# Second attention of a two-layer network: softmax probabilities turned by plain products with the identity

## The chip, the cores and the metric

The kernel runs on one core of a Trainium2 chip. The metric is device time in microseconds for one execution of the whole program. The engines of the core work side by side and meet at semaphores: PE (TensorE, matrix products; PEld in the profile is its loading of the stationary operand), DVE (VectorE), ACT (ScalarE), POOL (GpSimd) and SP (SyncE, which issues transfers).

## What is computed

The reference is a small network on 64 images, each a row of 324 tokens with 128 features (196 image patches and 128 text tokens): patch embedding, a first attention, a first mixture of experts, a second attention over windows, and a second mixture of experts. The change touches the second attention alone. Cut to that:

```python
def _mha(x, w_in, b_in, w_out, b_out):          # x: windows of W = 20 rows, 8 heads
    qkv = x @ w_in.T + b_in
    q, k, v = jnp.split(qkv, 3, axis=-1)
    ...
    scores = jnp.einsum('bqhd,bkhd->bhqk', q, k) / jnp.sqrt(hd)
    attn = jax.nn.softmax(scores, axis=-1)
    out = jnp.einsum('bhqk,bkhd->bqhd', attn, v).reshape(Bn, W, E)
    return out @ w_out.T + b_out
# windows start every HOP = 10 rows; their outputs are added back where they overlap
```

## The kernel before

The network's layers run one after the other, each as a stage with its own programs for the engines. The second attention is `window_attention`. Its program for each engine runs over the 64 images, written out for two images (`images`, with the two halves of the double buffers `u` = 0 and 1) and looped, so PE comes to a jump after every second image. Each image is cut into 32 blocks of 10 rows, and these into NGR = 8 groups of GW = 4 blocks.

For one group `n` PE does four things, in the order in which `one` writes them out:

- `turn` for the group two ahead. It waits for `weighted` (POOL has multiplied the raised scores by the inverse sums, L1300) and turns two tiles of 128x128 probabilities so that keys stand on the partitions. The turned tiles go to the PSUM tile PT. At the end of an image the group two ahead belongs to the next image.
- `attend(n)` (L1365): 16 products of 32x32 tiles with 40 columns, from the turned probabilities `pt` and the values `vb`.
- `values` for the group two ahead (L1359): one product of 128x128 with 128 columns. Its end raises `turned`, on which ACT's `evacuate` waits; ACT then copies PT into `pt` (L1437) and the values into `vb` (L1439) and raises `turned_in`, on which PE waits ahead of the group after next.
- In groups 1, 2 and 3 the scores of the next image (L1345), in all 256 small products of 32x32 tiles with 30 columns.

In group 0 follows the output projection of the image before (`project_out`, L1380). Its result is added by DVE (L1525, L1527, semaphore `z_in`), and PE waits for that ahead of the values of group 1. After group 7 stand the projections of the image after next (`project`, L1331 and L1332, 324 columns each). In what follows, the tail of an image is its groups 4 to 7, which have no scores.

All operands are f32. `pe.transpose` and `pe.matmul` take their operands in the same way here: the probabilities are the stationary operand and the identity `c["ident"]` is the one that moves. The profile lists each pass of PE as one MATMUL with its own LDWEIGHTS.

The probabilities of both parities stand in `pr`, 33 blocks of 32 columns for each of the two alignments, of which a `turn` takes four blocks from either.

Of the kernel before, what the change touches and what calls it, by code (L numbers as in the profile page):

```python
# [42 lines left out]
def wait_for(eng, sem, count):  # L43

    if isinstance(count, int) and count <= 0:
        return
    eng.wait_ge(sem, count)  # L47
# [1146 lines left out]
def window_attention(nc, c, turned_rows):  # L1194
# [12 lines left out]
    GW = 4  # L1207
# [8 lines left out]
    with Scope(nc, "at1") as s:  # L1216
# [9 lines left out]
        pr = [s.sb(f"pr{u}", [P, 2, NB + 1, WP]) for u in range(2)]  # L1226
# [7 lines left out]
        PT = [bank[:, 2 + u, 0:2 * P].rearrange("p (a h x) -> p a h x", a=2, x=16) for u in range(2)]  # L1234
# [15 lines left out]
        def images(eng, one):  # L1250

            one(0, 0)
            one(1, 1)
            with eng.Fori(1, B // 2 - 1) as i:
                for u in range(2):
                    one(2 * i + u, u)
            one(B - 2, 0)
            one(B - 1, 1)

        def exists(b):  # L1260
            return not isinstance(b, int) or 0 <= b < B

        def image(b):
            return turned_rows[:, bass.ds(PAD + b * L, L)]

        @block.sync
        def _(sp):
            for n, t in enumerate((wq, wk, wv, wo)):
                sp.dma_start(t[:, :], c["at1_w"][n, :, :]).then_inc(const_in, 16)
            sp.dma_start(cols[:, :], c["at1_cols"]).then_inc(const_in, 16)  # L1270
# [50 lines left out]
        @block.tensor  # L1321
        def _(pe):
            pe.wait_ge(const_in, 16 * 5)
            pe.wait_ge(cleared, NCLEAR)
            pe.wait_ge(doubled, 2)
            pe.wait_ge(bv_in, 1)
            pe.matmul(bank[:, 4, 0:P], wo[:, :], bv[:, :], start=True, stop=True).then_inc(bias_ps, 1)

            def project(b):
                wait_for(pe, shifted, NS * b)  # L1330
                pe.matmul(bank[:, 0, 0:L], wk[:, :], image(b), start=True, stop=True).then_inc(qk_ps, 1)  # L1331
                pe.matmul(bank[:, 1, 0:L], wq[:, :], image(b), start=True, stop=True).then_inc(qk_ps, 1)  # L1332

            def score_waits(b):
                pe.wait_ge(masked, b + 1)
                pe.wait_ge(k_in, b + 1)
                wait_for(pe, z_in, 2 * (b - 1))

            def score(b, u, n, half):

                for j in range(half * SB // 2, (half + 1) * SB // 2):
                    for r in range(PAIRS):
                        own = slice(WP * r, WP * (r + 1))
                        at = HOP * (n * SB + j)
                        last = pe.matmul(bank[own, n, 3 * HOP * j:3 * HOP * (j + 1)], qm[u][own, n * SB + j, :, :],  # L1345
                                         kx[u][own, at:at + 3 * HOP], start=True, stop=True)
                if half:
                    last.then_inc(scored, 1)

            def turn(b, u, n):  # L1350

                pe.wait_ge(weighted, NS * b + 1 + (GW * (n + 1) >= SB))
                pe.transpose(PT[n % 2][:, 0, :, :], pr[u][:, 0, GW * n + 1:GW * n + 5, :], c["ident"][:, :])  # L1353
                pe.transpose(PT[n % 2][:, 1, :, :], pr[u][:, 1, GW * n:GW * n + 4, :], c["ident"][:, :])

            def values(b, u, n):

                pe.wait_ge(spread, b + 1)
                pe.matmul(V[n % 2], xw[u][:, GW * n:GW * (n + 1), :], wv[:, :], start=True, stop=True).then_inc(turned, 1)  # L1359

            def attend(n):
                for r in range(PAIRS):
                    for w in range(GW):
                        keys = slice(WP * w, WP * (w + 1))
                        last = pe.matmul(bank[WP * r:WP * (r + 1), 4 + w, 4 * HOP * (n % GW):4 * HOP * (n % GW + 1)],  # L1365
                                         vb[n % GW][keys, WP * r:WP * (r + 1)], pt[n % GW][keys, 2 * r:2 * r + 2, :, :],
                                         start=True, stop=True)
                last.then_inc(attended, 1)

            def project_out(b):  # L1370
                pe.wait_ge(joined, 2 * (b + 1))
                if exists(b + 2):
                    pe.wait_ge(k_in, b + 3)
                    pe.wait_ge(q_in, b + 3)
                else:
                    pe.wait_ge(shifted, NS * B)
                    pe.wait_ge(z_in, 2 * b)
                for n in range(2):
                    of = own_o[:, :, 1 - n, :]
                    pe.matmul(Y[n], wo[:, :], of, start=True, stop=True).then_inc(y_ps, 1)  # L1380

            def one(b, u):
                scores = exists(b + 1)
                for n in range(NGR):
                    pe.wait_ge(turned_in, 2 * (NGR * b + n + 1))
                    if n == 0:
                        wait_for(pe, o_in, 4 * b)
                    if n == GW:
                        pe.wait_ge(o_in, 4 * b + 2)
                    ahead = (b, u, n + 2) if n + 2 < NGR else (b + 1, 1 - u, n + 2 - NGR)  # L1390
                    if exists(ahead[0]):
                        turn(*ahead)
                    attend(n)
                    if n == 1 and scores:
                        score_waits(b + 1)
                    if exists(ahead[0]):
                        values(*ahead)
                    for part, half in SCORES.get(n, ()) if scores else ():
                        score(b + 1, 1 - u, part, half)
                    if n == 0 and exists(b - 1):  # L1400
                        project_out(b - 1)
                if exists(b + 2):
                    project(b + 2)

            project(0)
            score_waits(0)
            for k in range(NS):
                for half in range(2):
                    score(0, 0, k, half)
            project(1)  # L1410
            for n in range(2):
                turn(0, 0, n)
                values(0, 0, n)
            images(pe, one)
            project_out(B - 1)
# [954 lines left out]
```

## Time and profile before

| | us |
|---|---|
| median of 3 runs | 4739.81 |
| lowest and highest of them | 4737.41, 4746.02 |
| the profiled execution, whole | 4729.94 |
| span of its trace | 4728.2 |
| mean granted TensorE clock, share of full speed | 0.768 |

The profiled execution is 9.9 us below the median of the runs. The trace gives for each engine when an instruction began, how long it took and what the engine had waited for. The granted clock of PE has two levels, 1.2 and 2.4 GHz, written as 0.5 and 1; a number between them is the mean over a stretch that had both. "Issue" as the reason for an idle stretch means that the profile shows nothing that the engine waited for. The window attention runs from about 1831 to 3231 us of the span.

### The profile page before, as it was taken

The numbers are of one execution on the slowest core, as the hardware profiler recorded it, in microseconds if no ns is written. First come the engines' busy times: TensorE is split into PE (matmuls) and PEld (weight loads), VectorE is DVE, ScalarE is ACT, GpSimd is POOL, SyncE is SP. The second block draws the span as 40 slices with busy tenths as digits, with TensorE's granted clock in tenths as the row PEclk, the third lists the DMA queues.
The fourth block names the chain that finished last, engine by engine and source line by source line (L and its number), as shares of the span: only waits on it lengthen the run. The fifth ranks groups of instructions, "written<-read, shape, count | busy, mean of one in ns | idle before, by whom it ended". The sixth has DMA issues, their size and how long they took to land. (4 is left out here: it accounts for less than half of the span.)

```text
span 4728.2 us, 132690 instructions
## 1 busy us (share of the span) xinstructions
PE 3129.6 (66%) x51577; PEld 2513.4 (53%) x51577; DVE 2299.5 (49%) x5549; ACT 1481.0 (31%) x3576; POOL 1722.5 (36%) x1636
## 2 busy tenths in 40 slices
PE   8699999970079907877877878876413236555554
PEld 8577777760079904555555555555412135444443
DVE  3466666666444475433333333336447899511110
ACT  0255555530034405333333333336100036311111
POOL 0244444404756501222222222220000035588887
PEclk9799999985589955777677776778855566678887
DMA  9400000002122242000000000003540000133333
GB/s 302 170 0 0 0 0 0 0 1 73 53 65 72 67 118 68 4 4 4 4 4 4 4 4 4 4 4 92 165 61 0 0 0 0 28 61 58 58 58 46
DMA packets 228282, 196.40 MB, mean 42 GB/s; under 512 B 70352, under 2 KB 197840, under 8 KB 226480
## 3 DMA queue, kind: packets, MB, share of 16 engines
q1 hardware_dynamic: 154192, 128.84, 9.4%
q0 software_dynamic: 50752, 46.50, 4.9%
q10 hardware_dynamic: 22944, 14.81, 1.1%
q8 instruction: 368, 6.03, 0.5%
q14 instruction: 26, 0.21, 0.0%
HBM read 110.33 MB, written 79.67 MB: 40 GB/s over the span
## 5 line engine op out<-in xcount | busy, mean ns | idle before, releaser
L1300 POOL TENSOR_TENSOR at_pr<-at_pr,at_inv 128x640 f32<-128x640 f32 x128 | 162.4, 1269 | 886.0 <-DVE at_inv L1519 886.0
L1437 ACT ACTIVATE at_pt<-at_bank 128x160 f32<-128x160 f32 x512 | 156.5, 306 | 931.4 <-PE at_bank L1359 931.4
L1359 PE MATMUL at_bank<-at_wv,at_xw 128*128 128x128 f32 x1024 | 334.4, 420 | 45.1 <-DVE wide_turned_rows L1527 44.3
L2173 PE MATMUL ffn_up<-ffn_xt,ffn_wu 128*128 128x324 f32 (+1 forms) x384 | 191.7, 659 | 240.2 <-DVE ffn_xt L2231 192.7
L2142 POOL DMA_INDIRECT out_dram<-ffn_y,ffn_at x192 | 304.7, 1587 | 63.6 <-issue 58.1
L2241 DVE TENSOR_TENSOR ffn_y<-ffn_yps,ffn_x 108x384 f32<-108x384 f32 x64 | 35.7, 557 | 527.4 <-DMA out_dram<-ffn_y,ffn_at 513.2
L1345 PE MATMUL at_bank<-at_kx,at_qm 32*32 32x30 f32 x16384 | 213.8, 202 | 109.5 <-issue 107.3
L1365 PE MATMUL at_bank<-at_pt,at_vb 32*32 32x40 f32 x16384 | 226.1, 240 | 72.8 <-issue 72.5
L1345 PEld LDWEIGHTS at_bank<-at_kx,at_qm 32*32 32x32 f32 x16384 | 183.2, 115 | 143.6 <-issue 119.4
L1365 PEld LDWEIGHTS at_bank<-at_pt,at_vb 32*32 32x32 f32 x16384 | 142.8, 120 | 213.4 <-issue 212.7
L2208 ACT ACTIVATE ffn_hid<-ffn_up,ffn_wu 128x324 f32<-128x324 f32 (+1 forms) x192 | 101.1, 529 | 490.3 <-PE ffn_up L2173 489.8
L1359 PEld LDWEIGHTS at_bank<-at_wv,at_xw 128*128 128x128 f32 x1024 | 209.6, 255 | 84.8 <-issue 51.3
L2173 PEld LDWEIGHTS ffn_up<-ffn_xt,ffn_wu 128*128 128x128 f32 (+1 forms) x384 | 94.0, 262 | 297.0 <-DVE ffn_xt L2231 149.8
L970 POOL DMA_INDIRECT token_out<-ffn_y,ffn_at x176 | 196.0, 1114 | 149.1 <-DVE ffn_y L1052 121.7
L363 POOL TENSOR_TENSOR at_k<-at_k,at_rope 128x256 f32<-128x256 f32 x162 | 114.4, 727 | 372.5 <-ACT at_k L517 372.5
L1986 PE MATMUL list_acc<-list_right,list_left 128*128 128x164 bf16 x1296 | 156.7, 295 | 121.7 <-DVE list_right L1955 121.7
L1515 DVE TENSOR_REDUCE at_sums<-at_pr 128x32 f32<-128x640 f32 x128 | 104.9, 820 | 259.0 <-ACT at_pr L1431 259.0
L457 PE MATMUL at_bank<-at_vb,at_pt 128*128 128x66 f32 x1296 | 181.6, 284 | 69.9 <-ACT at_pt L533 66.6
L2127 POOL DMA_INDIRECT ffn_x<-expert_rows,ffn_at x192 | 195.6, 1019 | 80.1 <-issue 57.6
L1353 PE MATMUL at_bank<-all_ident,at_pr 128*128 128x128 f32 x512 | 189.3, 370 | 43.2 <-issue 38.5
L457 PEld LDWEIGHTS at_bank<-at_vb,at_pt 128*128 128x128 f32 x1296 | 160.1, 194 | 105.3 <-DVE at_on L601 77.6
L1986 PEld LDWEIGHTS list_acc<-list_right,list_left 128*128 128x128 bf16 x1296 | 135.0, 123 | 143.3 <-DVE list_right L1955 104.7
(286 smaller groups left out, 8213.3 us busy)
## 6 DMA issues: line engine op xcount, KB each, us to landing
tok_x<-in_patches_dram SPq DMA_DIRECT2D x98, 384.0 KB, 3.8
sorted_rows<-wide_turned_rows SPq DMA_DIRECT2D x11, 1056.0 KB, 14.3
ffn_x<-sorted_rows SPq DMA_DIRECT2D x88, 132.0 KB, 2.1
add_y<-token_out SPq DMA_DIRECT2D x18, 576.0 KB, 4.2
h_keep<-front_h SPq DMA_DIRECT2D x6, 1728.0 KB, 15.1
out_dram<-back_h ACTq DMA_DIRECT2D x6, 1728.0 KB, 16.0
expert_rows<-lg_xn SPq DMA_DIRECT2D x54, 192.0 KB, 2.1
ffn_wd<-in_ffn_wd_dram SPq DMA_DIRECT2D x32, 192.0 KB, 3.0
```

The source lines that it names most:

```text
L457: last = pe.matmul(AV[:, r, 2 * m:2 * m + 2, :], pt[:, half, r, m, :], vb[:, m, 2 * half + r, :, :], start=True, stop=True)
L970: pool.indirect_dma_start(out=token_out[:, :], out_offset=bass.IndirectOffsetOnAxis(ap=at[c_][r][:, 0:1], axis=0), in_=y[c_][:, r, :], in_ ...
L1300: pool.tensor_tensor(part, part, inv[:, :, j0:j0 + SB].unsqueeze(3).broadcast_to([P, 2, SB, WIN]), ALU.mult).then_inc(weighted, 1)
L1345: last = pe.matmul(bank[own, n, 3 * HOP * j:3 * HOP * (j + 1)], qm[u][own, n * SB + j, :, :], kx[u][own, at:at + 3 * HOP], start=True, sto ...
L1353: pe.transpose(PT[n % 2][:, 0, :, :], pr[u][:, 0, GW * n + 1:GW * n + 5, :], c["ident"][:, :])
L1359: pe.matmul(V[n % 2], xw[u][:, GW * n:GW * (n + 1), :], wv[:, :], start=True, stop=True).then_inc(turned, 1)
L1365: last = pe.matmul(bank[WP * r:WP * (r + 1), 4 + w, 4 * HOP * (n % GW):4 * HOP * (n % GW + 1)], vb[n % GW][keys, WP * r:WP * (r + 1)], pt[ ...
L1437: act.activation(pt[n % GW][:, :, :, :].rearrange("p h a q -> p a h q"), PT[n % 2][:, :, :, 0:HOP], ACT.Copy).then_inc(turned_in, 1)
L1986: last = pe.matmul(acc[:, m, 0:GE * LO], left[u][:, f, m, :, :].rearrange("p a k -> p (a k)"), right[u][:, f, :, GE * m:GE * (m + 1)], sta ...
L2127: pool.indirect_dma_start(out=x[c_][:, r, :], out_offset=None, in_=rows[:, :], in_offset=bass.IndirectOffsetOnAxis(ap=at[c_][r][:, 0:1], a ...
L2142: pool.indirect_dma_start(out=out[:, :], out_offset=bass.IndirectOffsetOnAxis(ap=at[c_][r][:, 0:1], axis=0), in_=y[c_ % 2][:, r, :], in_of ...
L2173: pe.matmul(up[c_ % 2][0:M, m, 0:N], wu[v % 2][:, m * P:m * P + M], xt[c_ % 2][:, :], start=True, stop=True).then_inc(upped, 1)
```

## The change

Both transposes of `turn` become plain products with the identity. The operands, the places in `pr` and PT, the waits ahead and the order of all that surrounds them stay as they are. The two calls are written as a loop over the alignment `a`, so both now carry the line number 1354, and what follows stands one line lower in the changed file.

```diff
             def turn(b, u, n):
 
                 pe.wait_ge(weighted, NS * b + 1 + (GW * (n + 1) >= SB))
-                pe.transpose(PT[n % 2][:, 0, :, :], pr[u][:, 0, GW * n + 1:GW * n + 5, :], c["ident"][:, :])
-                pe.transpose(PT[n % 2][:, 1, :, :], pr[u][:, 1, GW * n:GW * n + 4, :], c["ident"][:, :])
+                for a in range(2):
+                    pe.matmul(PT[n % 2][:, a, :, :], pr[u][:, a, GW * n + 1 - a:GW * n + 5 - a, :], c["ident"][:, :],
+                              start=True, stop=True)
```

## Rows read from the trace of the kernel before

**Rows 1.** The page: span, PE's share, granted clock in 40 equal slices.

```profile
span 4728.2 us, 132690 instructions
...
PE 3129.6 (66%) x51577; PEld 2513.4 (53%) x51577; DVE 2299.5 (49%) x5549; ACT 1481.0 (31%) x3576; POOL 1722.5 (36%) x1636
...
PEclk9799999985589955777677776778855566678887
```

**Rows 2.** Stretches: length, busy PE, PEld, DVE, ACT, POOL (instructions), clock, DMA.

```profile
1790.00:1820.00 30.00, 24.26 (x84) 13.78 (x83) 23.52 (x83) 28.45 (x28) 0.00 (x0) 0.50 0.32 90
1842.70:1846.10 3.40, 3.02 (x7) 1.73 (x8) 2.89 (x6) 0.74 (x1) 1.88 (x2) 0.50 0.00 0
1846.10:1849.50 3.40, 3.40 (x66) 2.65 (x72) 0.10 (x1) 1.79 (x7) 2.91 (x3) 0.50 0.02 5
1849.50:1853.00 3.50, 3.50 (x224) 2.74 (x228) 0.35 (x1) 0.99 (x5) 0.00 (x0) 1.00 0.02 5
1850.00:3220.00 1370.00, 1099.89 (x34772) 779.35 (x34770) 525.77 (x944) 447.65 (x1448) 360.34 (x313) 0.74 0.02 4
```

**Rows 3.** PE's groups by shape, 1850 to 3220 us: busy, mean ns; idle before.

```profile
L1359 PE MATMUL at_bank<-at_wv,at_xw 128*128 128x128 f32 x1008 | 328.9, 420 | 45.1 <-DVE wide_turned_rows L1527 44.3 <-issue 0.7
L1365 PE MATMUL at_bank<-at_pt,at_vb 32*32 32x40 f32 x16128 | 222.8, 240 | 72.6 <-issue 72.5
L1345 PE MATMUL at_bank<-at_kx,at_qm 32*32 32x30 f32 x16128 | 209.9, 201 | 106.2 <-issue 106.2
L1353 PE MATMUL at_bank<-all_ident,at_pr 128*128 128x128 f32 x504 | 186.2, 369 | 41.7 <-issue 38.5 <-ACT at_vb L1439 1.4 <-ACT at_o L1446 0.6
L1354 PE MATMUL at_bank<-all_ident,at_pr 128*128 128x128 f32 x504 | 177.2, 352 | 0.0
```

**Rows 4.** Line 1354 alone: duration ns, least/median/most, of one transpose.

```profile
L1354 PE MATMUL at_bank<-all_ident,at_pr x512: 272/421/422, 1845.8 to 3225.9; 128*128 128x128 f32 x171
```

**Rows 5.** PE in order of time, at the first groups: start, us, what, count.

```profile
1846.03 0.63 PE L1359 MATMUL at_bank<-at_wv,at_xw 128*128 128x128 f32 x2
1846.46 0.42 PE L1353 MATMUL at_bank<-all_ident,at_pr 128*128 128x128 f32 x1
1846.67 0.42 PE L1354 MATMUL at_bank<-all_ident,at_pr 128*128 128x128 f32 x1
```

**Rows 6.** PE in order of time, low clock: a tail group; the first projection.

```profile
2315.29 0.80 PE L1359 MATMUL at_bank<-at_wv,at_xw 128*128 128x128 f32 x2
2315.88 0.42 PE L1353 MATMUL at_bank<-all_ident,at_pr 128*128 128x128 f32 x1
2316.09 0.42 PE L1354 MATMUL at_bank<-all_ident,at_pr 128*128 128x128 f32 x1
...
2316.82 0.80 PE L1359 MATMUL at_bank<-at_wv,at_xw 128*128 128x128 f32 x2
...
2362.86 1.29 PE L1331 MATMUL at_bank<-wide_turned_rows,at_wk 128*128 x2
```

**Rows 7.** PE in order of time, full clock: two tail groups begin.

```profile
2356.93 0.30 PE L1353 MATMUL at_bank<-all_ident,at_pr 128*128 128x128 f32 x1
2357.07 0.27 PE L1354 MATMUL at_bank<-all_ident,at_pr 128*128 128x128 f32 x1
...
2357.88 0.27 PE L1353 MATMUL at_bank<-all_ident,at_pr 128*128 128x128 f32 x1
```

**Rows 8.** PE in order of time, group 3 of an image, between two stops.

```profile
2309.01 0.32 PE L1365 MATMUL at_bank<-at_pt,at_vb 32*32 32x40 f32 x18 [0.36 <-issue]
2309.25 0.49 PE L1359 MATMUL at_bank<-at_wv,at_xw 128*128 128x128 f32 x2
2309.67 1.12 PE L1345 MATMUL at_bank<-at_kx,at_qm 32*32 32x30 f32 x108
2312.76 0.38 PE L1345 MATMUL at_bank<-at_kx,at_qm 32*32 32x30 f32 x20 [1.97 <-issue]
```

**Rows 9.** PE in order of time, full clock: six passes of plain products elsewhere.

```profile
1004.02 0.83 PE L710 MATMUL lg_lps<-lg_w,lg_xt 128*128 128x128 f32 x6
```

**Rows 10.** A stretch, columns as in rows 2: groups 0 to 3 of an image.

```profile
2301.42:2313.10 11.68, 8.45 (x404) 6.37 (x404) 4.51 (x9) 3.72 (x12) 2.59 (x3) 1.00 0.01 3
```

## The prediction

> **What bounds the kernel now.** I read the page first: PE is busy for 66% of the span of 4728.2 us, and in the slices of the window attention, the 16th to the 27th, its clock is granted at 0.5 to 0.8 [rows 1]. The view by stretches says it more closely: from 1850 to 3220 us PE is busy for 1099.89 of 1370 us, the other engines for 525.77 us or less, and the mean clock is 0.74, so about half of the time is spent at the low level (1.2 GHz) [rows 2]. These are 63 images of 21.7 us. PE sets the pace. Its idle time before, by groups, is 44.3 us for the values of group 1, released by DVE's L1527, and 72.5, 106.2 and 38.5 us of "issue" before L1365, L1345 and L1353 [rows 3].
>
> The second kind matters. Between two such stops PE did 18 passes of `attend`, 2 of the values and 108 of the scores, 128 in all, each with its weight load: 256 instructions from 2309.01 to 2312.76 us, 14.6 ns each [rows 8]. The passes themselves need less. I read the stops as PE running out of instructions where these are small and dense, which is an inference from the counts. Time that PE spends on larger work in those groups is then partly free.
>
> **What one turn costs.** `turn` runs 512 times. Now it issues two passes; the products of L1359, of the same shape and type, are listed twice each (1008 passes in 63 images of 8 groups) [rows 3]. So each of the 1024 transposes becomes two passes, and 1024 passes and as many weight loads are added. The length of a further pass: at the low clock, 1846.03 to 1846.46 us for two passes of a product, 0.215 us each, and 0.21 us from one transpose to the next [rows 5]. At full clock six passes of plain products take 0.83 us; less the 0.27 us that a single pass shows there, five steps of 0.11 us [rows 9, 7]. A transpose of L1354 takes 272 ns at least and 421 ns at the median, with a mean of 352 [rows 3, 4]. Since these are the two levels of the clock, (352 - 272) / (421 - 272) = 54% of them ran at the low one: 553 of 1024, and 471 at full clock. Without any cover the added passes cost 553 x 0.215 + 471 x 0.11 = 119 + 52 = 171 us.
>
> The Trainium skill has a rule that speaks against the change more strongly: in "TensorE: Matmul & The Clock Gate", section "Terms", it calls the transpose mode four times faster for FP32. An estimate by that page would add three passes for each transpose, about 510 us. The trace has a factor of two, since one product of this shape is two passes as long as a transpose.
>
> **What is hidden.** The turn in group 1 stands between the output projection and the wait for DVE; the 44.3 us are 0.7 us per image [rows 3]. It runs at full clock there, so its 0.22 us are inside that wait: 64 x 0.22 = 14 us. DVE's result isn't delayed, since the output projection stands ahead of the turn. The turns in groups 2 and 3 lie among the stops. There 0.22 us is covered, but four further instructions at 14.6 ns cost 0.06 us: 2 x 64 x 0.16 = 20 us hidden. If those stops aren't a lack of instructions, nothing is hidden and the 20 us come back. In group 0 and in the tail, where rows 6 show PE without a stop, nothing covers them. ACT gets each group later by the length of the turn, but it is busy for only 447.65 of 1370 us [rows 2] and PE needs its copies a whole group later; POOL, DVE and SP have no work added. Exposed: 171 - 14 - 20 = 137 us.
>
> **What the clock gives back.** This is the term that the trace of before doesn't show, so it has two bounds. In the tail at the low clock a group takes 1.53 us (2315.29 to 2316.82), at full clock 0.95 us (2356.93 to 2357.88) [rows 6, 7]. With the change they are 1.53 + 0.43 = 1.96 and 0.95 + 0.22 = 1.17 us. A tail group found at full clock is thus worth 0.79 us.
>
> Does PE's clock come back sooner with the products? The tail now stays low until the projection of 324 columns runs. With the change PE streams 128-column operands for 6 passes of 0.215 us in 1.96 us, 66% of the time, where it does so for 4 in 1.53, 56%. That is denser. What may be claimed depends on whether a transpose already counts as work for the clock. The trace has a place: from 1842.70 to 1846.10 us PE ran almost only plain projections, and the clock stayed at 0.5; from 1846.10 to 1849.50 transposes and products took turns, PE was busy throughout, and the clock rose to 1.00 behind it [rows 2, 5]. So the transposes seem to count, and the change adds only as much activity as it adds time. The falls of the clock come behind the stops in group 3, with one group's turn in a long thin stretch [rows 8], and two further passes fill little of that. I expect that the clock falls as often as now, and that it comes back within the tail in some 60% of the images, two groups early: 38 x 2 x 0.79 = 60 us. In half of these the projection behind it gains too: four passes of 324/128 x 0.215 = 0.54 us at the low clock (the row of two shows 1.29 us with the end of the second [rows 6]), half of that at full clock, 1.09 us, 19 x 1.09 = 21 us. In the other half PE comes to the jump, whose stop ends no sooner. Together 81 us. The bounds are nothing, and the whole of it in the third rival below.
>
> **The sum.** 137 - 81 = +56 us on the profiled execution's 4729.9 gives 4786; the median of the runs is 9.9 us above that execution, so **4795 us**.
>
> **Rivals.**
> First, **the clock doesn't come back sooner**: the time goes up by the whole 137 us, to 4877, and by up to 171 where the stops hide nothing, 4911. For it: the low stretches are long, and each added pass lengthens them. Against it: the tail gets denser by a sixth.
>
> Second, **gain and cost cancel** near 4740. That is the same mechanism with 137 us given back: with 0.79 us a group that is 2.7 tail groups of 4 in every image, projections left out. It takes 56 us more of regained clock than the forecast has.
>
> Third, and on the other side, **the clock stays up**. The place is the tail and the stop in group 3. If the products kept it at full clock throughout, groups 0 to 3 would take the 11.68 us that a fast image shows [rows 10] plus 0.22 + 0.12, the tail 4 x 1.17 = 4.7, the projection 1.1, and the stop at the jump, now 38.5 us in 32 pairs or 1.2 us and then 1.1 longer, 1.15 per image: 19.0 against 21.7 us, 64 x 2.7 = 173 us less, 4567. Between this and the first rival the time goes with the share of the low clock that is left: 310 us for all of it, and the kernel is faster than before once 44% of it (137 of 310) is gone. With two thirds gone it is 4877 - 207 = 4670, which I take as this rival's time. For it: a stage with transposes alone, 1790 to 1820 us, has PE busy for 24.26 of 30 us and the clock at 0.50 all along [rows 2]. Against it: the rise at 1849.5 us behind a stretch half of transposes [rows 2, 5].
> The Trainium skill states the rule that this rival needs, in the same page, section "Part 4: PE-mode transpose": the full clock isn't reached in transpose mode, which doesn't count as a busy PE in the same way. By that rule the change turns four of the six 128-column passes of a tail group from none into counted work, and the time would be the 4670 of the third rival. The stretch at 1790 us agrees with it, the one at 1846 us doesn't, so I don't follow it.
>
> That the change doesn't do what it says I leave out: the operands are the same and the products' kind is known from L1359.
>
> **How the numbers follow.** The forecast, between 4760 and 4845, has 0.45; the first rival 0.20; the cancelling one 0.13, of which 0.08 lies within 0.2% (9.5 us, about what a measurement of this kernel can tell from no change) and 0.05 below; the third 0.22. Slower is 0.45 + 0.20 = 0.65, same 0.08, faster 0.27. Since both signs have weight, the likeliest one's own range stands here: 4760 to 4845. The range for 8 in 10 leaves out the far end of the third rival (below 4650, some 0.1) and the upper part of the first (above 4885, some 0.08).
>
> **What the profile of the changed kernel would show.** Line 1354 with 2048 passes in place of 1024, at 0.21 and 0.11 us from pass to pass. Tail groups of 1.96 us at the low clock and 1.17 at full: if they are longer, weight loads that the products don't hide are the cause. The waits for L1527 shorter by some 14 us, the "issue" stops before L1345 and L1365 by some 20. A mean clock of 0.78 to 0.85 from 1850 us to the end of the stage, which would be about 1426 us long in place of 1370; with 0.74 the first rival holds, with 0.9 or more the third. The forecast is wrong if the falls in group 3 vanish, or if new ones come behind the jump, where PE now stands still with a faster projection ahead of it.

## The result, and the profile after

| | before | after |
|---|---|---|
| median, us | 4740.94 (4 runs) | 4821.77 (4 runs) |
| lowest and highest | 4737.41, 4746.02 | 4807.08, 4827.95 |
| span of the trace | 4728.2 | 4805.4 |
| granted clock, mean | 0.768 | 0.802 |

The changed kernel takes 1.0166 times as long, with a 95% interval of 1.0147 to 1.0185: 81 us slower. The forecast was 4795, in a range of 4650 to 4885. The sign came out, and the time lies in the range; the way to it did not, since two misses cancelled, as the sections below show.

Of the page of the changed kernel the lines that [rows 1] shows of the kernel before:

```profile
span 4805.4 us, 134738 instructions
...
PE 3170.5 (66%) x52601; PEld 2632.7 (55%) x52601; DVE 2304.4 (48%) x5549; ACT 1480.9 (31%) x3576; POOL 1722.6 (36%) x1636
...
PEclk9799999985599857788888888888765556678887
```

The added time lies in the window attention, where the clock digits of the 16th to the 27th slice went from 5, 6 and 7 to 7 and 8. The stage as one stretch (length, busy PE, PEld, DVE, ACT, POOL, clock), 77 us longer than the one in [rows 2]:

```profile
1850.00:3297.00 1447.00, 1127.61 (x35777) 886.18 (x35748) 530.67 (x943) 447.56 (x1448) 360.48 (x313) 0.86 0.02 4
```

PE is busy for 28 us more, though 1008 passes came in, and it stands idle for 319 us where it did for 270. So most of the 77 us are idle time. PE's groups by shape in the same stretch, against [rows 3]:

```profile
L1354 PE MATMUL at_bank<-all_ident,at_pr 128*128 128x128 f32 x2016 | 390.6, 325 | 83.6 <-issue 68.0 <-ACT at_o L1447 10.3 <-ACT at_vb L1440 1.4
L1360 PE MATMUL at_bank<-at_wv,at_xw 128*128 128x128 f32 x1008 | 287.8, 373 | 29.0 <-DVE wide_turned_rows L1528 26.5 <-issue 1.0
L1366 PE MATMUL at_bank<-at_pt,at_vb 32*32 32x40 f32 x16125 | 211.6, 225 | 76.9 <-issue 76.8
L1345 PE MATMUL at_bank<-at_kx,at_qm 32*32 32x30 f32 x16128 | 196.5, 193 | 129.6 <-issue 129.6
```

The passes doubled as expected. The wait for DVE's result in group 1 went from 44.3 to 26.5 us, which is the cover that the prediction named there. But the stops called "issue" grew by 57 us. Those ahead of `attend` and of the scores went from 72.5 + 106.2 = 179 us to 76.8 + 129.6 = 206 us, where the prediction had them fall by some 20. The one ahead of the turn, which is the stop behind the jump, went from 38.5 to 68.0 us.

Against [rows 4], line 1354 alone, duration in ns (least/median/most):

```profile
L1354 PE MATMUL at_bank<-all_ident,at_pr x2048: 272/275/580, 1844.8 to 3303.3; 128*128 128x128 f32 x187
```

The median pass is now one at full clock; it was one at the low clock.

Against [rows 6, 7], tail groups of the changed kernel in order of time (start, us, what), first at the low clock, then at full:

```profile
2337.65 0.79 PE L1360 MATMUL at_bank<-at_wv,at_xw 128*128 128x128 f32 x2
2338.23 1.06 PE L1354 MATMUL at_bank<-all_ident,at_pr 128*128 128x128 f32 x4
...
2339.60 0.80 PE L1360 MATMUL at_bank<-at_wv,at_xw 128*128 128x128 f32 x2
```

```profile
2318.87 0.61 PE L1354 MATMUL at_bank<-all_ident,at_pr 128*128 128x128 f32 x4
...
2320.02 0.61 PE L1354 MATMUL at_bank<-all_ident,at_pr 128*128 128x128 f32 x4
```

They take 1.95 and 1.15 us; the prediction had 1.96 and 1.17. The price of a pass was right.

What the prediction didn't have stands behind the jump, in group 0 of every second image. The same view:

```profile
2301.78 0.71 PE L1354 MATMUL at_bank<-all_ident,at_pr 128*128 128x128 f32 x4 [2.68 <-issue]
2302.41 0.30 PE L1366 MATMUL at_bank<-at_pt,at_vb 32*32 32x40 f32 x17
2304.75 0.39 PE L1366 MATMUL at_bank<-at_pt,at_vb 32*32 32x40 f32 x15 [2.04 <-issue]
2305.07 0.80 PE L1360 MATMUL at_bank<-at_wv,at_xw 128*128 128x128 f32 x2
2305.65 2.34 PE L1381 MATMUL at_bank<-at_own_o,at_wo 128*128 128x320 f32 x4
```

PE comes out of the jump's stop (2.68 us), turns the tiles, does 17 of the 32 passes of `attend`, and stops again for 2.04 us. Behind that the clock is low: the output projection takes 2.34 us, and the values 0.80 us. In the kernel before the same place, behind another jump, ran through:

```profile
2366.62 0.32 PE L1353 MATMUL at_bank<-all_ident,at_pr 128*128 128x128 f32 x1 [1.48 <-issue]
2366.78 0.27 PE L1354 MATMUL at_bank<-all_ident,at_pr 128*128 128x128 f32 x1
2366.99 0.35 PE L1365 MATMUL at_bank<-at_pt,at_vb 32*32 32x40 f32 x32
2367.27 0.49 PE L1359 MATMUL at_bank<-at_wv,at_xw 128*128 128x128 f32 x2
2367.59 1.24 PE L1380 MATMUL at_bank<-at_own_o,at_wo 128*128 128x320 f32 x4
```

Averaged over 61 images, from the starts of the turns in both traces, the time from group 0's turn to group 1's went from 2.61 to 4.03 us; 61 x 1.42 is 87 us, more than the whole 77. The four tail groups went from 6.81 to 6.27 us, groups 2 and 3 from 6.92 to 7.44, and the rest is 0.1 us shorter.

### The profile page after: what moved, and what is told of

Read it like the earlier page. It is cut to its first block and busy times, and to the rows that moved or that the text cites. A ratio compares the mean times of both kernels' runs of the same rounds, so it can differ in the third digit from the quotient of the medians.

```text
span 4805.4 us, 134738 instructions
## 1 busy us (share of the span) xinstructions
PE 3170.5 (66%) x52601; PEld 2632.7 (55%) x52601; DVE 2304.4 (48%) x5549; ACT 1480.9 (31%) x3576; POOL 1722.6 (36%) x1636
## 5 line engine op out<-in xcount | busy, mean ns | idle before, releaser
L1354 PE MATMUL at_bank<-all_ident,at_pr 128*128 128x128 f32 x2048 | 397.4, 326 | 85.0 <-issue 68.0
L1354 PEld LDWEIGHTS at_bank<-all_ident,at_pr 128*128 128x128 f32 x2048 | 337.5, 230 | 146.0 <-issue 99.6
L1360 PE MATMUL at_bank<-at_wv,at_xw 128*128 128x128 f32 x1024 | 292.3, 373 | 29.0 <-DVE wide_turned_rows L1528 26.5
L1345 PE MATMUL at_bank<-at_kx,at_qm 32*32 32x30 f32 x16384 | 200.4, 193 | 133.1 <-issue 130.9
L1366 PE MATMUL at_bank<-at_pt,at_vb 32*32 32x40 f32 x16384 | 214.8, 225 | 77.1 <-issue 76.8
L1345 PEld LDWEIGHTS at_bank<-at_kx,at_qm 32*32 32x32 f32 x16384 | 169.0, 106 | 168.3 <-issue 143.4
L1360 PEld LDWEIGHTS at_bank<-at_wv,at_xw 128*128 128x128 f32 x1024 | 182.3, 223 | 63.4 <-issue 34.9
```

The lines of the kernel that those rows point to most:

```text
L1354: pe.matmul(PT[n % 2][:, a, :, :], pr[u][:, a, GW * n + 1 - a:GW * n + 5 - a, :], c["ident"][:, :], start=True, stop=True)
```

## The experiments

Each ratio is to the kernel before, run on the same chip, with its 95% interval.

### Which passes count for the clock

Each transpose issued twice:

```diff
-                pe.transpose(PT[n % 2][:, 0, :, :], pr[u][:, 0, GW * n + 1:GW * n + 5, :], c["ident"][:, :])
-                pe.transpose(PT[n % 2][:, 1, :, :], pr[u][:, 1, GW * n:GW * n + 4, :], c["ident"][:, :])
+                for a in (0, 0, 1, 1):
+                    pe.transpose(PT[n % 2][:, a, :, :], pr[u][:, a, GW * n + 1 - a:GW * n + 5 - a, :], c["ident"][:, :])
```

> Each of the two transposes of a turn is issued twice, into the same place, as transposes: four passes and four weight loads per turn, as many as in the changed kernel, and none of them a plain product. Theory 1, transposes count as activity of PE like products and the clock comes back sooner because more is streamed: the same time as the changed kernel, 4822 us within 20, and a mean clock of 0.86 in the stage as there. Theory 2, only plain products count: the clock in the stage stays at 0.74 as before, and the time goes up by the uncovered passes alone, to 4877 us or more.

Measured: 4835.57 us, 1.0182 (1.0165 to 1.0199). The stage of this kernel, then of the changed kernel, both from 1850 to 3200 us, columns as above:

```profile
1850.00:3200.00 1350.00, 1045.50 (x32700) 781.49 (x32698) 486.43 (x868) 411.13 (x1328) 331.80 (x289) 0.83 0.02 4
```

```profile
1850.00:3200.00 1350.00, 1049.00 (x33343) 823.93 (x33314) 493.67 (x878) 415.30 (x1343) 335.42 (x292) 0.86 0.02 4
```

Without a single plain product in `turn` the clock rose from 0.74 to 0.83 and the time to that of the changed kernel. Against the kernel before with its instruction borders at the same place (last part of this section) it rose from 0.67. So transposes count, and what raises the clock is that PE streams more. The rest, 0.83 against 0.86, may say that a transpose counts for a little less than a product; the two times don't tell them apart. The Trainium skill's statement in "TensorE: Matmul & The Clock Gate", "Part 4: PE-mode transpose", that a transpose doesn't count as a busy PE in the same way, is not what this kernel shows, where the added passes are all transposes and the clock is 0.83.

One of the two as a product:

```diff
-                pe.transpose(PT[n % 2][:, 0, :, :], pr[u][:, 0, GW * n + 1:GW * n + 5, :], c["ident"][:, :])
+                pe.matmul(PT[n % 2][:, 0, :, :], pr[u][:, 0, GW * n + 1:GW * n + 5, :], c["ident"][:, :],
+                          start=True, stop=True)
```

> Only the first of the two transposes of a turn becomes a product: three passes per turn. Theory 1 (activity of any kind): about half of the change, 4780 us, mean clock in the stage near 0.80. Theory 2 (the kind of pass): two of the five 128-column passes of a tail group newly counted; about the same. If the cost is in a switch between the two kinds of pass, this kernel, which switches twice in each turn, costs as much as the whole change or more.

Measured: 4790.53 us, 1.0100 (1.0074 to 1.0126), but the clock of the stage was 0.70, below the kernel before, where both theories wanted 0.80. The time fitted and the reason did not. A cost of switching between the two kinds of pass, the third expectation, is out too: this kernel switches twice in each turn and is the cheaper one. Its trace has a stop that the kernel before doesn't have, ahead of the output projection in group 0 (23.5 us from 1850 to 3050 us), and the clock of groups 0 to 3 is 0.73 where it was 0.88. Something besides the number of passes moved.

### What the stops are

The page of the kernel before has a DMA queue called "instruction" (packets, MB, share):

```profile
q8 instruction: 368, 6.03, 0.5%
```

That is 16384 bytes a packet. In the window attention of that trace PE has 122 stops of 1 us or more in front of small passes or turns. Half of them end between 1.35 and 1.55 us behind the landing of such a packet, the median 1.41 us, while the packets follow each other at 3.8 us. So the stops end when instructions have come in, which the prediction could only infer from counts.

Spare wide products in group 3, where the scores of the second half are written afterwards:

```diff
             def score(b, u, n, half):
 
+                for k in range(2 if n and half else 0):
+                    pe.matmul(bank[:, 1, 240:480].rearrange("p (k x) -> p k x", x=60), wv[:, :],
+                              c["ident"][:, 0:60].unsqueeze(1).broadcast_to([P, 4, 60]), start=True, stop=True)
                 for j in range(half * SB // 2, (half + 1) * SB // 2):
```

> The kernel before, plus two spare plain products of 240 columns (four passes, 0.2 us each at full clock) ahead of the second half of group 3's scores, written where those scores are then written. If the stop in group 3 is a lack of instructions, the 0.8 us are spent while instructions arrive and cost next to nothing, and the clock, which now falls behind that stop, falls less often: the time goes below the kernel before, some 4680 us. If the stop isn't a lack of instructions, 64 x 0.8 = 51 us are added and the clock gives a part back: 4740 to 4790 us.

Measured: 4673.03 us, 0.9838 (0.9822 to 0.9855). Work was added and 77 us went. Its stage, and its stops:

```profile
1850.00:3050.00 1200.00, 968.39 (x32019) 688.45 (x32021) 471.03 (x859) 406.19 (x1325) 332.42 (x288) 0.85 0.02 4
```

```profile
L1348 PE MATMUL at_bank<-at_kx,at_qm 32*32 32x30 f32 x16384 | 228.0, 207 | 29.9 <-issue 27.6 <-POOL at_qm L1280 2.2
L1368 PE MATMUL at_bank<-at_pt,at_vb 32*32 32x40 f32 x16384 | 206.7, 220 | 42.6 <-issue 41.6 <-ACT at_vb L1442 0.3
L1356 PE MATMUL at_bank<-all_ident,at_pr 128*128 128x128 f32 x512 | 164.6, 321 | 141.0 <-issue 124.0 <-ACT at_o L1449 11.9 <-ACT at_vb L1442 2.9
```

The stops in the scores, over the whole stage, fell from 107 to 28 us, where the 256 added passes stand. Groups 0 to 3 did not get shorter by it: they take 0.97 us more per image, at a mean clock of 0.79 where it was 0.88. The gain lies in the tail, 4.77 us where it was 6.81, at 0.95 where it was 0.55. The last tail group runs at full clock in 58 of 61 images; before it did so in none. What grew is the stop ahead of L1356, from 38.5 to 124.0 us: with the tail at full clock PE reaches the jump sooner and waits longer behind it.

Spare small products at the same place:

```diff
+                for k in range(16 if n and half else 0):
+                    own = slice(WP * (k % 4), WP * (k % 4 + 1))
+                    pe.matmul(bank[own, 1, 240 + k:241 + k], wv[own, 0:32], c["ident"][own, 0:1],
+                              start=True, stop=True)
```

> The kernel before, plus 16 spare plain products of 32x32 with one column at the same place in group 3: 32 passes and 32 weight loads, 64 small instructions per image, with next to no streaming. If instructions arrive at 14.6 ns each and are what PE lacks there: 64 x 64 x 14.6 ns = 60 us more, 4800 us. If they cost only PE's own pace of 11 ns per pass with its load: 22 us more, 4762 us, or nothing where the stop covers them.

Measured: 4804.03 us, 1.0108 (1.0089 to 1.0126), 54 us for 4096 instructions that stream next to nothing, 13.3 ns each. The added instructions also move the borders described below, to the 193rd instruction behind the jump. The kernel before with borders at the 201st is 10 us faster than as it is, so the move doesn't explain the 54 us, and the price may be somewhat higher. Wide passes in this place pay for themselves and small ones do not: what PE lacks there is instructions.

### Which groups of the change cost

Products for some of the turns only; a turn works for the group two ahead, so those done in groups 4 to 7 have `n` in (6, 7, 0, 1), as below, and those done in groups 0 to 3 have it in (2, 3, 4, 5):

```diff
+                for a in range(2):
+                    turned_by = pe.matmul if n in (6, 7, 0, 1) else pe.transpose
+                    ...
```

> Products only for the turns that PE does in groups 4 to 7; transposes in groups 0 to 3. The prediction priced the tail at 64 x 4 x 0.43 us at the low clock or 0.22 at full, less what the clock gives back there. If the whole change is made in the tail, this kernel takes the changed kernel's time less the exposed part of groups 0 to 3, about 4800 us, with a clock near the changed kernel's 0.86. If the clock gives back more in the tail than the passes cost, it is at or below the kernel before.

> Products only for the turns that PE does in groups 0 to 3. The prediction's cover says: group 0 exposed (14 us), groups 1 to 3 hidden but for four more instructions each, so 15 to 30 us more than before, 4765 to 4780. If the stops don't hide the passes but move behind them, the cost is the passes' whole length at full clock, 64 x 4 x 0.22 = 56 us, and with the further instructions at 13 to 15 ns up to 70: 4800 to 4820.

Measured: products in the tail alone 4774.39 us, 1.0064 (1.0040 to 1.0088), clock of the stage 0.74; in groups 0 to 3 alone 4716.94 us, 0.9946 (0.9929 to 0.9962), clock 0.82. Their stages, tail first:

```profile
1850.00:3200.00 1350.00, 1098.68 (x33594) 828.07 (x33587) 504.57 (x898) 427.13 (x1382) 345.52 (x300) 0.74 0.02 4
```

```profile
1850.00:3200.00 1350.00, 1092.94 (x35086) 813.98 (x35073) 533.00 (x942) 447.92 (x1444) 361.01 (x313) 0.82 0.02 4
```

Neither expectation held for the front, which is 27 us faster than before, and in the tail the time was 26 us less than expected and the clock nowhere near 0.86. There the mean hides two changes: in the tail the clock rose from 0.55 to 0.67, and in groups 0 to 3 it fell from 0.88 to 0.73, with a new stop ahead of the output projection of 41.8 us in all. The parts add up to +3 us, the whole change to +81. Parts that don't add up, and the odd clock of the kernel with one product, asked for something that the number of instructions changes besides their cost.

### The jump

PE's loop written out for four images:

```diff
-            images(pe, one)
+            one(0, 0)
+            one(1, 1)
+            with pe.Fori(0, (B - 4) // 4) as i:
+                for k in range(4):
+                    one(4 * i + 2 + k, k % 2)
+            one(B - 2, 0)
+            one(B - 1, 1)
```

> The kernel before, with PE's loop written out for four images in place of two, so 15 jumps in place of 31 and the same work. If the stop ahead of group 0 after every second image belongs to the jump, the 38.5 us of it halve and those behind it lose little: 15 to 25 us less, about 4725 us. If it is any stop for want of instructions, the time stays within 5 us of the kernel before.

> The kernel with the two spare wide products in group 3 (4673 us), with PE's loop written out for four images. There the stop ahead of group 0 is 124 us in all, since PE comes to the jump with its work done sooner, and the clock falls behind it. If the jump is the cause, half of the 124 us goes and with it half of the low stretches behind it: some 60 to 80 us less, about 4605 us. If not, 4673 us.

Measured: 4679.68 us, 0.9867 (0.9849 to 0.9884), for the loop over four images alone, 65 us where 15 to 25 were expected; 4597.85 us, 0.9694 (0.9678 to 0.9710), with the spare wide products. In the second the stop ahead of the first turn went from 124.0 to 60.8 us and the clock from 0.85 to 0.89:

```profile
L1356 PE MATMUL at_bank<-all_ident,at_pr 128*128 128x128 f32 x512 | 160.0, 313 | 82.2 <-issue 60.8 <-ACT at_o L1455 16.3 <-ACT at_vb L1448 2.9
```

```profile
1850.00:3050.00 1200.00, 988.10 (x34016) 707.33 (x34014) 508.14 (x915) 432.41 (x1407) 353.85 (x306) 0.89 0.02 4
```

This is a version that beats both kernels, by 3.1% and 4.6%. In the first only 12 of the 65 us are in the stop that is called the jump's (38.5 to 26.1 us). The other "issue" stops fell by 16 us (ahead of the scores from 107.3 to 96.5, ahead of `attend` from 72.5 to 67.8), and the clock went from 0.74 to 0.76. How the rest divides wasn't tried; the longer loop also puts the borders described next elsewhere in its third and fourth image.

### The place of the borders

Counted over everything that the trace holds of PE's queue, the stops behind a jump come at multiples of 256 instructions from each other: in the kernel before at the 385th, 641st and 897th, in the changed one at the 56th, 568th and 824th. Before, the border at the 129th had no stop. The change adds instructions ahead of the loop too (images 0 and 1 are written out), so it also shifts the loop against these borders. Spare small products of four instructions each, once, ahead of the first image, shift it alone; there are 46, 28, 18 and 46 of them in the four kernels (the changed one twice, then the kernel before twice):

```diff
+            for k in range(46):
+                own = slice(WP * (k % 4), WP * (k % 4 + 1))
+                pe.matmul(bank[own, 5, k:k + 1], wv[own, 0:32], c["ident"][own, 0:1], start=True, stop=True)
             project(0)
             score_waits(0)
```

> The changed kernel with 46 spare products of 32x32 with one column (184 instructions of PE) once, ahead of the first image. Its work in the loop is the same, but its loop begins 184 instructions later. In the trace PE's stops behind a jump lie 256 instructions apart, at the 56th, 568th and 824th instruction in the changed kernel and at the 129th (no stop), 385th, 641st and 897th in the kernel before. Here they would be at the 128th and so on. Theory A, the place of these borders makes most of the new stop in group 0: the stop of 2.1 us in attend goes, and with it the low clock behind it, 60 to 80 us less than the changed kernel, 4745 to 4765 us. Theory B, the passes themselves cost the time: 4822 us within 8.

> The same with 28 spare products (112 instructions): borders at the 200th instruction behind the jump. Theory A: no stop in group 0, the stops of groups 2 and 3 elsewhere, a time near that of the kernel with borders at the 128th, within 25 us. Theory B: 4822 us within 8.

> The kernel before with 18 spare products (72 instructions) ahead of the first image: its borders lie at the 57th instruction behind the jump, where the changed kernel has them. Theory A: a stop of about 2 us in group 0 of every second image and a lower clock behind it, 40 to 80 us more than before, 4785 to 4820 us; the changed kernel against this one is then the price of the passes at the same place of the borders. Theory B: no change, within 5 us of before.

> The kernel before with 46 spare products (184 instructions): borders at the 201st instruction behind the jump, as in the changed kernel with 28. Theory A: within 25 us of before, and the difference of the changed kernel at the same place is the price of the passes with all that they do to the clock. Theory B: no change, within 5 us of before.

Measured, with the ratio to the kernel before as it is:

| first border behind the jump | transposes | products | products dearer by |
|---|---|---|---|
| 57th / 56th | 4818.97 us, 1.0166 (1.0151 to 1.0181) | 4821.77 us, 1.0166 (1.0147 to 1.0185) | 3 us, by the ratios 0 |
| 129th / 128th | 4743.45 us, the kernel before, 1 | 4754.36 us, 1.0021 (1.0009 to 1.0034) | 11 us |
| 201st / 200th | 4732.87 us, 0.9980 (0.9970 to 0.9990) | 4771.02 us, 1.0059 (1.0044 to 1.0073) | 38 us |

Theory A, that the place of the borders makes the new stop, holds in both directions. The kernel before, with nothing added but 18 small products at its start, takes the changed kernel's time. Its place behind the jump, in order of time:

```profile
2304.74 0.33 PE L1353 MATMUL at_bank<-all_ident,at_pr 128*128 128x128 f32 x1 [1.88 <-issue]
2304.90 0.27 PE L1354 MATMUL at_bank<-all_ident,at_pr 128*128 128x128 f32 x1
2305.10 0.31 PE L1365 MATMUL at_bank<-at_pt,at_vb 32*32 32x40 f32 x19
2307.43 0.38 PE L1365 MATMUL at_bank<-at_pt,at_vb 32*32 32x40 f32 x13 [2.02 <-issue]
2307.74 0.80 PE L1359 MATMUL at_bank<-at_wv,at_xw 128*128 128x128 f32 x2
2308.33 2.34 PE L1380 MATMUL at_bank<-at_own_o,at_wo 128*128 128x320 f32 x4
```

It has the changed kernel's second stop (2.02 us against 2.04), after 19 passes of `attend` in place of 17, and the same low clock behind it, down to the 2.34 us of the output projection. And the changed kernel with its loop 184 instructions later has lost that stop:

```profile
2336.11 0.71 PE L1354 MATMUL at_bank<-all_ident,at_pr 128*128 128x128 f32 x4 [1.44 <-issue]
2336.74 0.35 PE L1366 MATMUL at_bank<-at_pt,at_vb 32*32 32x40 f32 x32
2337.03 0.49 PE L1360 MATMUL at_bank<-at_wv,at_xw 128*128 128x128 f32 x2
2337.35 1.24 PE L1381 MATMUL at_bank<-at_own_o,at_wo 128*128 128x320 f32 x4
```

The stages of the pair at the 57th and 56th differ in clock, 0.67 with transposes and 0.86 with products (above), at equal times:

```profile
1850.00:3200.00 1350.00, 1083.57 (x31939) 762.52 (x31927) 482.65 (x868) 412.20 (x1331) 334.10 (x290) 0.67 0.02 4
```

So the products give back nearly all that their passes cost, where there is much low clock to give back. At the 128th the changed kernel's stage has the same clock as at the 56th, to 0.01:

```profile
1850.00:3200.00 1350.00, 1092.00 (x34643) 862.56 (x34643) 515.74 (x913) 434.86 (x1405) 349.00 (x305) 0.85 0.02 4
```

The return lies in the tail, as forecast. At the borders of the kernel before, its mean clock from group 4 to the projections went from 0.55 to 0.73; the projections began at full clock in 52 of 61 images with products and in 1 with transposes. What the denser tail gains, the stop behind the jump takes back in part. It grew by 22 to 39 us at each of the three places (from 42.2 to 68.0, 38.5 to 77.5 and 49.4 to 71.5 us). The stops ahead of `attend` and the scores moved by +14, -42 and 0 us.

The experiments on parts of the change also had their borders elsewhere (one product at the 92nd, the tail at the 88th, the front at the 97th instruction, the spare wide products at the 104th). The kernel with doubled transposes has as many instructions as the changed one and the same borders, so that comparison stands. The front's gain of 27 us and the tail's loss of 30 us are not the price of those groups alone, and what these would be at equal borders stays open. The spare wide products end 60 us below the best of the three places of the kernel before; other places weren't tried. The loop over four images begins where the kernel before does.

## Why the prediction came out, and where it was wrong

- **The passes.** Right: two for one, 0.21 and 0.11 us each, tail groups of 1.95 and 1.15 us against 1.96 and 1.17 foretold. The Trainium skill's factor of four for FP32 ("TensorE: Matmul & The Clock Gate", "Terms") didn't show: line 1354 has twice the passes, and a pass of a product is as long as a transpose.
- **Group 0.** This step failed. The prediction had its turn exposed at its own length, 14 us, and left the stops of PE where they were, so a shift of the loop stood in the sum at nothing. Group 0 took 87 us more, for the stop that the shifted loop brought and the low clock behind it. Of the 81 us of the result, the shift of the borders alone makes 67 to 76: the changed kernel at the place of the kernel before is at 4754 us, and the kernel before at the place of the changed one at 4819. The prediction had named new falls of the clock behind the jump as a sign of being wrong, and they came. It named the place, not this cause.
- **What is hidden.** This step failed in its larger part. The cover in group 1 was there (the wait for DVE shrank by 18 us, 14 foretold). But "20 us hidden" in the stops of groups 2 and 3, and with it stops ahead of `attend` and the scores "by some 20" shorter, came out as 28 us longer; at equal borders these moved by +14, -42 and 0 us, so no fixed amount is hidden there. The prediction had read the stops rightly as a lack of instructions, priced at 14.6 ns against some 13.3 measured, but asked neither what they become when the clock is higher nor where the borders of the supply fall after the change.
- **What the clock gives back.** The direction and the mechanism were right: transposes count (doubled ones raise the clock as well), PE gets denser, and the clock comes back within the tail. The size, 81 us, was too small. PE is busy for only 28 us more than before, though the passes were priced at 171, so by this estimate about 143 us came back as shorter work; part of it went into the longer stop behind the jump. The prediction had the clock back in 60% of the images; in the changed kernel the projections began at full clock in 54 of 61 images, before in 1. The clock of the stage came to 0.86, just above the 0.78 to 0.85 foretold.
- **The sum.** The forecast was +56: 137 of exposed passes less 81. The measured +77 of the traces is 28 of busy time and 49 of idle time. At equal borders the exchange of transposes for products costs 3 to 38 us, below the forecast. A missing 67 us or more of shift and a return of the clock that was set too low cancelled in the total. That the time fell into the range was luck.
- **The rivals.** The first (the clock stays as it was) and the third (the clock stays up) are out: 0.86 lies between 0.74 and 1. The one that cancelled near 4740 comes closest to what the exchange does by itself, as the 4754 us of the shifted changed kernel show.

## What to carry to other kernels

Before pricing an edit of a loop of many small instructions on PE, count where the borders of its instruction supply fall behind the jump, and compare versions at the same borders; a few idle instructions ahead of the loop are enough to shift them, and here they were worth 67 to 86 us. An engine that stops for want of instructions has room for wide work and none for small work, and wide work in the stop can pay for itself through the clock. A loop with half the jumps helped here by 1.3%, of which the jump's own stop was the smaller part.

## What the hardware showed that was not expected

- 18 small products at the start of a stage, 72 instructions issued once, made the kernel 1.7% slower.
- The stops of PE behind a jump lie at multiples of 256 instructions from each other, and its supply brings one instruction per 13 to 15 ns: 14.6 from the trace of before, 13.3 from the added small products.
- Two spare products of 240 columns per image made the kernel 1.6% faster, and 3.1% together with a loop over four images.
- Doubled transposes raised the mean clock of the stage from 0.74 to 0.83.
